# Token softmax of a Trainium2 megakernel split by blocks of 128 tokens

## Chip, core and metric

The kernel runs as one program on one core of a Trainium2 chip. The metric is the device time of an execution in microseconds (us), the median of the runs. Engines: TensorE (PE in the profile, PEld its weight loads), VectorE (DVE), ScalarE (ACT), GpSimd (POOL) and SyncE (SP), which only issues DMAs.

## What is computed

Input x is [32, 256, 128] in fp32: 32 batches of 256 tokens with 128 channels. Four layers follow, each `x = x + attention(layernorm(x)) + ffn(layernorm(x))`. The change touches only the ffn of the first, which the program calls layer 0 and the change "Layer 1". That ffn has an attention of its own, over the 16 heads of one and the same token, and then a gated sum over eight experts:

```
q = (h @ Wq + bq).reshape(b, t, H, HD)
kv = ((h @ Wdown + bdown) @ Wup + bup).reshape(b, t, H, 2 * HD)
k, v = jnp.split(kv, 2, axis=-1)
att = jnp.einsum('bthd,btgd->bthg', q, k) / np.sqrt(HD).astype(np.float32)
att = jax.nn.softmax(att, axis=-1)
out = jnp.einsum('bthg,btgd->bthd', att, v).reshape(b, t, D)
x = x + (out @ Wo + bo)
h2 = _rmsnorm(x, gamma2)
gate = jax.nn.softmax(h2 @ Wg + bg, axis=-1)
combined = jnp.einsum('btd,edf,bte->btf', h2, We, gate)
return x + combined
```

H is 16 and HD 8, so `att` has 16 x 16 = 256 scores for each token. With the tokens on the 128 partitions, the 256 tokens of a batch are two blocks b = 0 and 1, and the scores are a tile of 128 x 256 for each block. This is called the token softmax below, against the usual attention over 256 tokens, which stands beside it in every layer.

## The kernel before

Layers run one after the other. Within a layer the 32 batches are software-pipelined: a step n works on batch n+3 (statistics, norm), n+2 (projections A, scores and token softmax), n+1 (maxima M, transposed maxima T, value products and mix) and n (exponentials E, weighted values V, ffn tiles F) and n-1 (output O, Y, finish). Each engine has its own list of what it does in a step, in the order in which it does it: `ORDER` for TensorE (line 87), `SCALAR_ORDER`, `VECTOR_ORDER` and `GPSIMD_ORDER` below it. Engines are in order, so an action that waits holds up all behind it. Hand-overs are semaphores.

TensorE writes into a ring of three PSUM tiles of 1024 columns. The tiles of a step take slots 0, 1, 2, 0, ... in the order of `ORDER` (without V and Y), and a tile can be filled only when the one before it in its slot was read. So the place of a word in `ORDER` sets what it waits for. In layer 0 the words are: A0 transposed input, A1 q and k, A3 q, k, v of the token softmax, A2 values; M0 to M7 the scores of the usual attention whose maxima VectorE takes (line 1021); T0 the transposed maxima (ScalarE line 799, VectorE line 1028, both called nmT here); E0 to E7 the scores again, for the exponential on ScalarE (line 781); V0 to V7 the weighted sum of values; O0 and O1 the output, which VectorE divides by the sums (rz, line 1008, and ot, line 1012); F0 to F3 mix, its projection, x1 and the gate; F4 and F5 the experts, weighted on ScalarE (line 841); Y the sum of everything (36 matmuls into pY), which "finish" adds to the residual (line 1158).

The token softmax goes around three engines. GpSimd multiplies q and k in "products0" and "products1" (one for each block, four instructions of 128 x 512 each, line 1284). VectorE sums them in "scores0" and "scores1" (line 1033) into `att`, a tile for both blocks (its buffers are called qk and shared in the trace). "softmax_in" takes the largest score of each head (am, line 1045) and subtracts it (line 1046), for both blocks in one instruction each, 128 x 512. ScalarE's "tokens" takes the exponential (line 834). "softmax_out" sums (line 1053), inverts (line 1054) and multiplies (line 1055). GpSimd then multiplies by v in "values0" and "values1" (line 1296), having waited once, ahead of both, for line 1055:

```
pool.wait_ge(L.att_ready, m + 1)
for b in bs:
```

VectorE sums these in "mix0" and "mix1" (line 1059). Products of block 0 use one buffer (g), of block 1 another (prod), and products of scores and of values take turns in it: "products1" waits for "mix1". GpSimd's order in a step is base (lines 1260, 1262: two sums), values0, x1 (lines 1303 to 1311), lowest (line 1271), values1, products0, products1, rstd (lines 1228 to 1243) and norm (line 1252, one tensor input with two scalars for each partition). VectorE's "stats" (line 921) is what rstd waits for.

"softmax_out" is the last word of VectorE's step, so it stands between nmT of this step and O0 of the next; "softmax_in" stands ahead of M7, and "tokens" is ahead of T0 in ScalarE's list. The gate's softmax is F3 (scores, line 1101, maximum, line 1105), "router" on ScalarE (exponential, line 809), "gate" on VectorE (lines 1110, 1111) and "scale" on ScalarE.

Of the kernel before, what the change touches and what calls it, by code (L numbers as in the profile page):

```python
# [33 lines left out]
ACT = mybir.ActivationFunctionType  # L34
# [3 lines left out]
P = 128  # L38
BLK = S // P
H, HD = 16, 8  # L40
# [9 lines left out]
SCALE = float(1.0 / np.sqrt(np.float32(HD)))  # L50
# [7 lines left out]
def columns(fields):  # L58
# [26 lines left out]


ORDER = [
    "A0 O0 F0 M0 F1 A1 A3 O1 E0 M1 F2 E1 F3 M2 Y E2 V0 V1 M3 E3 M4 F4 E4 V2 V3 M5 E5 F5 E6 V4 V5 M6 E7 M7 V6 V7 "
    "A2 T0",
    "A0 O0 A1 O1 Y M0 E0 M1 E1 M2 E2 V0 V1 M3 E3 M4 E4 V2 V3 M5 E5 F0 V4 V5 F1 T0 A2",  # L90
    "A0 O0 F0 O1 A1 F1 F2 M0 F3 M1 F4 F5 M2 F6 F7 M3 E0 M4 E1 M5 E2 F8 V0 V1 M6 E3 E4 M7 E5 V2 V3 F9 T0 V4 V5 E6 "
# [10 lines left out]


SCALAR_ORDER = [
# [4 lines left out]
]  # L109
VECTOR_ORDER = [  # L110
    "O0 M0 F1 rest A3 M1 M2 F3 mix0 gate M3 finish M4 mix1 M5 scores0 stats M6 scores1 softmax_in M7 T0 "
    "softmax_out",
# [610 lines left out]
def scalar_program(nc, block, B, layer_state, full, read, dram, xres, pOZ):  # L723
    @block.scalar
    def _(act):
        for L in layer_state:
# [78 lines left out]
            def router_exp(m):  # L805
                act.wait_ge(L.router_in, m + 1)
                if l == 0:
                    for b in range(BLK):
                        t = act.activation(B.gl[:, b, :], B.gl[:, b, :], ACT.Exp, bias=B.gs[:, b:b + 1])
                else:  # L810
                    t = act.activation(B.gl[:, :, :], B.gl[:, :, :], ACT.Exp)
                t.then_inc(L.router_exp, 1)

            def gates_scaled(m):

                act.wait_ge(L.gate_sum, m + 1)
                for b in range(BLK):
                    t = act.activation(B.gl[:, b, :], B.gl[:, b, :], ACT.Copy, scale=B.r2[:, b:b + 1])
                t.then_inc(L.gate_ready, 1)
                act.wait_ge(L.gate_ready, 2 * m + 1)  # L820
                for b in range(BLK):
                    t = act.activation(B.gl[:, b, :], B.gl[:, b, :], ACT.Copy, scale=B.gs[:, b:b + 1])
                t.then_inc(L.gate_ready, 1)
# [5 lines left out]
                    read(act, L, n, "F", k - 2)  # L829
                act.activation(B.sg[:, k % 2, 0:width], tile[:, 0:width], ACT.Silu).then_inc(L.gated, 1)  # L830

            def token_exp(m, p, s):
                act.wait_ge(L.att_in, m + 1)
                act.activation(B.att[p], B.att[p], ACT.Exp, scale=SCALE).then_inc(L.att_exp, 1)

            def weighted_experts(m, b):

# [21 lines left out]
            def choice_exp(m, p, s):  # L859
# [4 lines left out]
            actions = {  # L864
                "oz": (0, lambda m, p, s: sums_out(m)), "on": (-1, lambda m, p, s: normalised(m)),
                "load": (4, load), "A0": (2, transposed), "A2": (2, values_spread), "high": (2, high), "middle": (2, middle), "T0": (1, maximum_transposed),
                "tokens": (2, token_exp), "hidden": (1, choice_hidden), "choice": (1, choice_exp),
                "scale": (0, lambda m, p, s: gates_scaled(m)), "router": (0 if l == 0 else 1, lambda m, p, s: router_exp(m))}
            for k in range(L.TE):
                actions[f"E{k}"] = (0, lambda m, p, s, k=k: exponentials(m, k))  # L870
# [13 lines left out]
def vector_program(nc, block, B, layer_state, full, read, c, w_loaded, consts_loaded, constb, constb_ready):  # L884
    @block.vector
    def _(dve):
        dve.wait_ge(consts_loaded, 2 * DMA)
        dve.tensor_copy(constb[:, :], B.staged).then_inc(constb_ready, 1)
        for L in layer_state:
# [140 lines left out]
            def token_scores(m, p, b):  # L1030

                dve.wait_ge(L.score_ready, PIECES * (2 * m + b) + PIECES)
                dve.tensor_reduce(B.att[p][:, b, :], B.prod[b].rearrange("p (a d) -> p a d", d=HD), AX.X, ALU.add)\
                   .then_inc(L.score_read, 1)

            def token_views(p):
                att = B.att[p].rearrange("p b (h g) -> p (b h) g", g=H)
                am = B.am[:, :, :].rearrange("p b h -> p (b h)")
                return att, am, am.unsqueeze(2).to_broadcast([P, BLK * H, H])

            def token_softmax_in(m, p):
                att, am, spread = token_views(p)
                chain = Chain(dve, L.token, 3, m)
                dve.wait_ge(L.score_read, 2 * m + 2)
                chain(dve.tensor_reduce(am, att, AX.X, ALU.max))
                dve.tensor_tensor(att, att, spread, ALU.subtract).then_inc(L.att_in, 1)

            def token_softmax_out(m, p):
                att, am, spread = token_views(p)
                chain = Chain(dve, L.token, 3, m)  # L1050
                chain.i = 1
                dve.wait_ge(L.att_exp, m + 1)
                chain(dve.tensor_reduce(am, att, AX.X, ALU.add))
                chain(dve.reciprocal(am, am))
                dve.tensor_tensor(att, att, spread, ALU.mult).then_inc(L.att_ready, 1)

            def token_mix(n, p, b):
                dve.wait_ge(L.value_ready, PIECES * (2 * n + b) + PIECES)
                dve.tensor_reduce(B.mix[:, p, b * D:(b + 1) * D], B.prod[b].rearrange("p (a g) -> p a g", g=H),
                                  AX.X, ALU.add).then_inc(L.value_read, 1)  # L1060
# [35 lines left out]
            def gate_in(n):  # L1096
                tile, done = full(dve, L, n, "F", 3)
                dve.wait_ge(L.r2_ready, n + 1)
                need(dve, L.gate_ready, 2 * n)
                for b in range(BLK):  # L1100
                    t = dve.scalar_tensor_tensor(B.gl[:, b, :], tile[:, b * E8:(b + 1) * E8], B.r2[:, b:b + 1],
                                                 w("bgate"), ALU.mult, ALU.add)
                t.then_inc(done, 1)
                read(dve, L, n, "F", 3)
                dve.tensor_reduce(B.gs[:, :], B.gl[:, :, :], AX.X, ALU.max, negate=True).then_inc(L.router_in, 1)

            def gate_out(n):
                chain = Chain(dve, L.router, 1, n)
                dve.wait_ge(L.router_exp, n + 1)
                chain(dve.tensor_reduce(B.gs[:, :], B.gl[:, :, :], AX.X, ALU.add))  # L1110
                dve.reciprocal(B.gs[:, :], B.gs[:, :]).then_inc(L.gate_sum, 1)
# [70 lines left out]
            if l == 0:  # L1182
                actions.update({
                    "scores0": (2, lambda m, p, s: token_scores(m, p, 0)), "scores1": (2, lambda m, p, s: token_scores(m, p, 1)),
                    "softmax_in": (2, lambda m, p, s: token_softmax_in(m, p)),
                    "softmax_out": (2, lambda m, p, s: token_softmax_out(m, p)),
                    "mix0": (1, lambda m, p, s: token_mix(m, p, 0)), "mix1": (1, lambda m, p, s: token_mix(m, p, 1)),
                    "F1": (0, x1), "F3": (0, lambda m, p, s: gate_in(m)), "gate": (0, lambda m, p, s: gate_out(m))})
            if l in (1, 2):
# [14 lines left out]
def gpsimd_program(nc, block, B, layer_state, read, c, consts_loaded, cleared, w_loaded):  # L1204
    @block.gpsimd
    def _(pool):
# [12 lines left out]
        for L in layer_state:  # L1219
# [64 lines left out]
                        pool.tensor_tensor(out, qh, kg, ALU.mult).then_inc(L.score_ready, 1)  # L1284

            def value_products(m, q, *bs):
                pool.wait_ge(L.att_ready, m + 1)
                for b in bs:
                    part = H // PIECES
                    vd = B.tok[:, q, b, 2 * D:3 * D].rearrange("p (d g) -> p d g", d=HD).unsqueeze(1)\  # L1290
                        .to_broadcast([P, part, HD, H])
                    for i in range(0, H, part):
                        ah = B.att[q][:, b, i * H:(i + part) * H].rearrange("p (h g) -> p h g", h=part).unsqueeze(2)\
                            .to_broadcast([P, part, HD, H])
                        out = B.prod[b][:, i * HD * H:(i + part) * HD * H].rearrange("p (h d g) -> p h d g", h=part, d=HD)
                        pool.tensor_tensor(out, ah, vd, ALU.mult).then_inc(L.value_ready, 1)
# [16 lines left out]
            def choose(m, q, s):  # L1313
# [11 lines left out]
                "products0": (2, lambda m, p, s: score_products(m, p, 0)), "products1": (2, lambda m, p, s: score_products(m, p, 1)),  # L1325
                "x1": (0, second_norm),
                "values0": (1, lambda m, p, s: value_products(m, p, 0)), "values1": (1, lambda m, p, s: value_products(m, p, 1)), "choose": (1, choose)}
            pool.wait_ge(L.prepared, 2 if l == 0 else 1)
            steps(in_order(GPSIMD_ORDER[l], actions))
# [167 lines left out]
```

## Time and profile before

| | before |
|---|---|
| median of 3 runs | 4065.04 us (4065.0 to 4065.48) |
| the profiled execution | 4064.93 us |
| its span, first to last instruction | 4062.8 us |
| PE busy | 3489.6 us, 86% |
| DVE busy | 2678.5 us, 66% |
| ACT busy | 1947.1 us, 48% |
| POOL busy | 1391.4 us, 34% |
| mean granted TensorE clock | 0.958 |

Busy shares are over all four layers. Layer 0 is the first 1194 us or so of the span. Rows of the timeline begin with the start in us from the start of the span and the duration; the brackets at the end give the idle time of the engine ahead of the row, and what ended it. "x4" means that four instructions of one kind are merged in a row.

### The profile page before, as it was taken

How to read it: one execution, taken by the hardware profiler on the slowest of the kernel's cores; microseconds unless marked ns; L12 is line 12 of the kernel's file. 1: busy time of each engine (PE TensorE's matmuls, PEld its weight loads, DVE VectorE, ACT ScalarE, POOL GpSimd, SP SyncE). 2: the span in 40 equal slices, each digit the busy share in tenths (PEclk: the TensorE clock that was granted, in tenths of full speed). 3: DMA queues.
4: the chain of work that ended last, by engine and by line, in shares of the span. 5: the costliest groups of instructions: out<-in, count | busy, mean ns of one | idle time of the engine just before them, and what ended most of it. 6: DMA issues, size and time to landing. Idle time of an engine off the chain costs nothing.

```text
span 4062.8 us, 77223 instructions
## 1 busy us (share of the span) xinstructions
PE 3489.6 (86%) x29188; PEld 2594.8 (64%) x29188; DVE 2678.5 (66%) x5289; ACT 1947.1 (48%) x3203; POOL 1391.4 (34%) x1677
## 2 busy tenths in 40 slices
PE   3787888888867999999599999999999997999998
PEld 2555555555546777777477777777777775777776
DVE  5777777777735656565366666666666654777775
ACT  1445545554434555555244444444444443666665
POOL 8888888888822111111100101001010002222221
PEclk8999999999988999999799999999999998999999
DMA  2111111111112222222211111111111102222221
GB/s 81 42 40 41 41 41 43 44 44 44 41 51 69 69 64 67 66 65 62 67 40 30 39 35 33 42 31 39 34 33 41 30 15 58 73 74 74 73 74 48
DMA packets 367969, 203.00 MB, mean 50 GB/s; under 512 B 26736, under 2 KB 366832, under 8 KB 367216
## 3 DMA queue, kind: packets, MB, share of 16 engines
q1 hardware_dynamic: 345072, 181.29, 16.1%
q10 hardware_dynamic: 22528, 16.79, 1.4%
q8 instruction: 233, 3.82, 0.4%
q14 instruction: 136, 1.11, 0.1%
HBM read 28.10 MB, written 16.78 MB: 11 GB/s over the span
## 4 chain that ended last, share of the span: by engine, by line
PE 62%; DVE 18%; ACT 9%; issue 7%; DMA 1%; SPq 1%; ACTq 0%; DVEq 0%; POOL 0%
PE ring L468 44%; DVE nm L1021 7%; PE pOZ L468 7%; PE pY L468 7%; ACT prob L781 2%; PE ring L568 2%; DVE xb L1072 2%; ACT g L841 1%; ACT wsel L841 1%; DVE acc L1072 1%; DVE res L944 1%; DMA x<-xres 1%; DVE nmT L1028 1%; DVE tok L966 1%; ACT sg L830 1%
## 5 line engine op out<-in xcount | busy, mean ns | idle before, releaser
L1021 DVE TENSOR_REDUCE nm<-ring 128x4 f32<-128x1024 f32 (+1 forms) x896 | 1084.9, 1218 | 360.5 <-PE ring L468 345.6
L781 ACT ACTIVATE prob<-ring 128x1024 f32<-128x1024 f32 x896 | 911.0, 1031 | 674.3 <-PE ring L468 665.4
L468 PE MATMUL ring<-KS,QS 126*128 126x256 bf16 x4096 | 612.3, 266 | 51.6 <-DVE nm L1021 21.1
L468 PE MATMUL ring<-QS,KS 128*128 128x256 bf16 (+1 forms) x4096 | 590.8, 260 | 69.5 <-DVE acc L1072 29.9
L468 PE MATMUL ring<-xnT,w_even 128*128 128x256 f32 x2304 | 550.4, 390 | 24.6 <-DVE nm L1021 18.2
L468 PE MATMUL ring<-constb_sb 128*128 128x256 bf16 x2048 | 481.0, 276 | 39.6 <-DVE nm L1021 28.3
L468 PEld LDWEIGHTS ring<-KS,QS 126*128 126x128 bf16 x4096 | 368.3, 101 | 198.1 <-issue 50.9
L468 PEld LDWEIGHTS ring<-QS,KS 128*128 128x128 bf16 x4096 | 355.0, 98 | 216.7 <-issue 73.7
L468 PEld LDWEIGHTS ring<-xnT,w_even 128*128 128x128 f32 x2304 | 436.0, 196 | 89.0 <-DVE nm L1021 27.0
L468 PE MATMUL pOZ<-prob,V 128*32 128x256 f32 (+1 forms) x8192 | 481.1, 358 | 3.7 <-ACT prob L781 3.5
L1271 POOL TENSOR_TENSOR parts<-res,parts 128x512 bf16<-128x512 f32 x128 | 148.3, 1159 | 694.0 <-ACT parts L765 694.0
L830 ACT ACTIVATE sg<-ring 128x512 f32<-128x512 f32 x320 | 177.3, 554 | 357.2 <-PE ring L468 356.8
L1120 DVE TENSOR_TENSOR g<-ring,sg 128x512 f32<-128x512 f32 (+1 forms) x256 | 168.1, 656 | 261.9 <-ACT sg L830 260.7
L1260 POOL TENSOR_TENSOR xb<-x,w_even 128x256 f32<-128x256 f32 x64 | 46.3, 724 | 807.0 <-DVE xo L1158 807.0
L468 PEld LDWEIGHTS pOZ<-prob,V 128*32 128x32 f32 x8192 | 210.6, 109 | 162.0 <-issue 76.3
L1228 POOL TENSOR_SCALAR ve<-mv 128x2 f32<-128x2 f32 x128 | 29.2, 228 | 827.9 <-issue 629.5
L468 PEld LDWEIGHTS ring<-constb_sb 128*128 128x128 bf16 x2048 | 178.9, 97 | 155.3 <-DVE nm L1021 71.6
L468 PE MATMUL ring<-xnT,w_odd 128*128 128x256 f32 (+1 forms) x960 | 244.6, 392 | 15.1 <-ACT xnT L747 15.1
L468 PEld LDWEIGHTS ring<-w_even,g 128*128 128x128 f32 x2048 | 233.5, 192 | 22.7 <-issue 13.2
L468 PE MATMUL ring<-w_even,g 128*128 128x128 f32 x2048 | 245.7, 278 | 1.1 <-ACT prob L781 1.1
L468 PE MATMUL ring<-w_even,sg 128*128 128x512 f32 (+2 forms) x512 | 182.9, 483 | 55.4 <-DVE nm L1021 40.4
L1252 POOL TENSOR_SCALAR xn<-x,mv,rstd 128x128 f32<-128x128 f32 x256 | 202.2, 798 | 16.0 <-issue 14.9
(175 smaller groups left out, 5220.6 us busy)
## 6 DMA issues: line engine op xcount, KB each, us to landing
QS<-parts SPq DMA_DIRECT2D x1152, 64.0 KB
KS<-parts SPq DMA_DIRECT2D x1152, 64.0 KB
xres<-xo SPq DMA_DIRECT2D x96, 128.0 KB, 1.9
x<-xres ACTq DMA_DIRECT2D x96, 128.0 KB, 2.0
x<-x_dram ACTq DMA_DIRECT2D x32, 128.0 KB, 2.1
QS<-nmT SPq DMA_DIRECT2D x256, 8.0 KB, 1.8
out_dram<-xo SPq DMA_DIRECT2D x32, 128.0 KB, 2.0
w_even<-w_dram SPq DMA_DIRECT2D x1, 4038.0 KB, 12.5
```

Source lines behind the costliest of these rows:

```text
L468: return pe.matmul(out, lhsT, rhs, start=start, stop=stop, skip_group_check=loose)
L568: t = pe.transpose(out, B.oz[:, r * S + b * P:r * S + (b + 1) * P], ident)
L781: act.activation(B.prob[:, k % PROBS, :], tile[:, :], ACT.Exp, scale=SCALE).then_inc(done, 1)
L830: act.activation(B.sg[:, k % 2, 0:width], tile[:, 0:width], ACT.Silu).then_inc(L.gated, 1)
L841: t = act.activation(B.weighted[b][:, e * D:(e + 1) * D], tile[:, e * D:(e + 1) * D], ACT.Copy, scale=B.gl[:, b, e:e + 1])
L944: dve.tensor_tensor(B.res[:, :, :], src, B.parts[:, q, :, 0, :], ALU.subtract).then_inc(ready, 1)
L1021: dve.tensor_reduce(B.nm[:, b, h0:h0 + heads], tile[:, :].rearrange("p (h k) -> p h k", k=keys), AX.X, ALU.max, negate=True).then_inc(done, 1)
L1072: t = dve.scalar_tensor_tensor(part, out, weight(e), part, ALU.mult, ALU.add)
L1120: dve.tensor_tensor(g, tile[:, BANK:BANK + width], B.sg[:, k % 2, 0:width], ALU.mult).then_inc(done, 1)
L1252: t = pool.tensor_scalar(B.xn[:, p, b * D:(b + 1) * D], B.x[:, s, b * D:(b + 1) * D], B.mv[:, b, 0:1], B.rstd[:, b:b + 1], ALU.subtract, A ...
L1260: t = pool.tensor_tensor(B.xb[:, s, :], B.x[:, s, :], w("bo"), ALU.add)
L1271: pool.tensor_tensor(B.parts[:, q, :, 2, :], B.res[:, :, :], B.parts[:, q, :, 1, :], ALU.subtract)\
```

## The change

The token softmax is made for each block apart. "softmax_in" becomes "in0" and "in1", "tokens" becomes "tokens0" and "tokens1", "softmax_out" becomes "out0" and "out1", each on a tile of 128 x 256 with counts of its own in the semaphores; "values0" waits for out0 and "values1" for out1. In VectorE's list out0 stands behind M5 and stats, in1 behind M7, out1 at the end of the step. mix0 moves ahead of M2, finish ahead of M3, the gate behind M3, mix1 ahead of M4, scores0 behind M4 with in0 behind it. On ScalarE "router" moves from behind E2 to ahead of it, tokens0 stands behind F5, tokens1 behind T0. On TensorE M2 and F3 change places. GpSimd's list stays.

```diff
 ORDER = [
-    "A0 O0 F0 M0 F1 A1 A3 O1 E0 M1 F2 E1 F3 M2 Y E2 V0 V1 M3 E3 M4 F4 E4 V2 V3 M5 E5 F5 E6 V4 V5 M6 E7 M7 V6 V7 "
+    "A0 O0 F0 M0 F1 A1 A3 O1 E0 M1 F2 E1 M2 F3 Y E2 V0 V1 M3 E3 M4 F4 E4 V2 V3 M5 E5 F5 E6 V4 V5 M6 E7 M7 V6 V7 "
     "A2 T0",
...
 SCALAR_ORDER = [
-    "A0 F0 high load on E0 middle F2 E1 E2 router E3 scale F4 E4 E5 F5 E6 E7 oz A2 tokens T0",
+    "A0 F0 high load on E0 middle F2 E1 router E2 E3 scale F4 E4 E5 F5 tokens0 E6 E7 oz A2 T0 tokens1",
...
 VECTOR_ORDER = [
-    "O0 M0 F1 rest A3 M1 M2 F3 mix0 gate M3 finish M4 mix1 M5 scores0 stats M6 scores1 softmax_in M7 T0 "
-    "softmax_out",
+    "O0 M0 F1 rest A3 M1 mix0 M2 F3 finish M3 gate mix1 M4 scores0 in0 M5 stats out0 M6 scores1 M7 in1 T0 out1",
...
-            def token_exp(m, p, s):
-                act.wait_ge(L.att_in, m + 1)
-                act.activation(B.att[p], B.att[p], ACT.Exp, scale=SCALE).then_inc(L.att_exp, 1)
+            def token_exp(m, p, b):
+                act.wait_ge(L.att_in, 2 * m + b + 1)
+                act.activation(B.att[p][:, b, :], B.att[p][:, b, :], ACT.Exp, scale=SCALE).then_inc(L.att_exp, 1)
...
+            def token_softmax_in(m, p, b):
+                att, am, spread = token_views(p, b)
+                chain = Chain(dve, L.token, 6, m)
+                chain.i = 3 * b
+                dve.wait_ge(L.score_read, 2 * m + b + 1)
+                chain(dve.tensor_reduce(am, att, AX.X, ALU.max))
+                dve.tensor_tensor(att, att, spread, ALU.subtract).then_inc(L.att_in, 1)
...
+            def token_softmax_out(m, p, b):
+                att, am, spread = token_views(p, b)
+                chain = Chain(dve, L.token, 6, m)
+                chain.i = 3 * b + 1
+                dve.wait_ge(L.att_exp, 2 * m + b + 1)
                 chain(dve.tensor_reduce(am, att, AX.X, ALU.add))
                 chain(dve.reciprocal(am, am))
                 dve.tensor_tensor(att, att, spread, ALU.mult).then_inc(L.att_ready, 1)
...
             def value_products(m, q, *bs):
-                pool.wait_ge(L.att_ready, m + 1)
                 for b in bs:
+                    pool.wait_ge(L.att_ready, 2 * m + b + 1)
```

## Rows read from the trace of the kernel before

**Rows 1.** the page's busy tenths of GpSimd, in 40 slices of the span
```profile
POOL 8888888888822111111100101001010002222221
```

**Rows 2.** view of line 1055, 200 to 1200 us; the second row is who waited for it
```profile
L1055 DVE TENSOR_TENSOR shared<-shared,am x14: 692/692/693, 220.7 to 1131.8; 128x512 f32<-128x512 f32 x14
  POOL g L1296: 109.4, 27
```

**Rows 3.** timeline of one step, 602 to 638 us
```profile
602.35 1.21 DVE L1021 TENSOR_REDUCE nm<-ring 128x4 f32<-128x1024 f32 x1
...
606.30 1.06 PE L468 MATMUL ring<-KS,QS 126*128 126x256 bf16 x4
...
606.75 4.92 POOL L1296 TENSOR_TENSOR g<-qk,tok 128x512 f32<-128x512 f32 x4 [3.83 <-DVE qk L1055]
...
606.97 0.42 DVE L1012 TENSOR_TENSOR ot<-ring,rz 128x256 f32<-128x256 f32 x1
...
607.54 1.19 PE L468 MATMUL ring<-w_even,sg 128*128 128x128 f32 x4 [0.19 <-DVE ot L1012]
...
620.60 0.61 PE L468 MATMUL ring<-KS,QS 126*128 126x256 bf16 x4
...
621.42 1.20 DVE L1021 TENSOR_REDUCE nm<-ring 128x4 f32<-128x1024 f32 x1
...
622.68 1.99 PE L468 MATMUL ring<-w_even,sg 128*128 128x512 f32 x4 [0.59 <-DVE nm L1021]
...
624.71 2.17 ACT L841 ACTIVATE g<-ring,gl 128x128 f32<-128x128 f32 x8 [1.09 <-PE ring L468]
...
631.33 0.23 POOL L1228 TENSOR_SCALAR ve<-mv 128x2 f32<-128x2 f32 x1
...
631.88 1.99 ACT L781 ACTIVATE prob<-ring 128x1024 f32<-128x1024 f32 x2
...
635.68 0.72 POOL L1260 TENSOR_TENSOR xb<-x,w_even 128x256 f32<-128x256 f32 x1
...
636.88 1.21 DVE L1021 TENSOR_REDUCE nm<-ring 128x4 f32<-128x1024 f32 x1
```

**Rows 4.** chain that ended last, in order of time, at the seam: start, us, what
```profile
604.55 0.41 DVE nmT L1028
604.96 0.60 DVE am L1053
```

**Rows 5.** waits, 200 to 1200 us: total, times, longest
```profile
DVE gs L1110 <- ACT gl L809: 61.4, 29, 5.4
```

**Rows 6.** groups of DVE and ACT by form, 200 to 1200 us: busy, mean ns, idle before
```profile
L1033 DVE TENSOR_REDUCE shared<-prod 128x256 f32<-128x2048 f32 x14 | 31.8, 2274 | 0.0
L1054 DVE RECIPROCAL am<-am 128x32 f32<-128x32 f32 x27 | 9.5, 353 | 0.9
L834 ACT ACTIVATE shared<-shared 128x512 f32<-128x512 f32 x14 | 8.8, 630 | 17.2 <-DVE shared L1046 17.2
```

**Rows 7.** timeline, GpSimd and DVE at the same time, at three places
```profile
110.96 1.66 POOL L1252 TENSOR_SCALAR xn<-x,mv,rstd 128x128 f32<-128x128 f32 x2
111.26 0.69 DVE L1046 TENSOR_TENSOR qk<-qk,am 128x512 f32<-128x512 f32 x1
...
636.02 0.93 DVE L1046 TENSOR_TENSOR shared<-shared,am 128x512 f32<-128x512 f32 x1
636.36 1.08 POOL L1262 TENSOR_TENSOR rt<-xn,w_even 128x256 f32<-128x256 f32 x1
...
952.02 0.72 POOL L1260 TENSOR_TENSOR xb<-x,w_even 128x256 f32<-128x256 f32 x1
952.04 1.25 DVE L1046 TENSOR_TENSOR qk<-qk,am 128x512 f32<-128x512 f32 x1
```

**Rows 8.** timeline of the first steps of the layer
```profile
85.22 4.92 POOL L1296 TENSOR_TENSOR g<-shared,tok 128x512 f32<-128x512 f32 x4 [2.55 <-DVE shared L1055]
...
115.51 0.69 DVE L1055 TENSOR_TENSOR qk<-qk,am 128x512 f32<-128x512 f32 x1
```

More of the change, by code:

```diff
@@ L866, in _ @@
                 "load": (4, load), "A0": (2, transposed), "A2": (2, values_spread), "high": (2, high), "middle": (2, middle), "T0": (1, maximum_transposed),
-                "tokens": (2, token_exp), "hidden": (1, choice_hidden), "choice": (1, choice_exp),
+                "tokens0": (2, lambda m, p, s: token_exp(m, p, 0)),
+                "tokens1": (2, lambda m, p, s: token_exp(m, p, 1)), "hidden": (1, choice_hidden), "choice": (1, choice_exp),
                 "scale": (0, lambda m, p, s: gates_scaled(m)), "router": (0 if l == 0 else 1, lambda m, p, s: router_exp(m))}
@@ L1034, in token_scores, with token_views @@
                    .then_inc(L.score_read, 1)
[L1036 to L1044, printed above, removed]
+            def token_views(p, b):
+                att = B.att[p][:, b, :].rearrange("p (h g) -> p h g", g=H)
+                am = B.am[:, b, :]
+                return att, am, am.unsqueeze(2).to_broadcast([P, H, H])
+            def token_softmax_in(m, p, b):
[3 more added lines that the diff above has]
+                dve.wait_ge(L.score_read, 2 * m + b + 1)
                 chain(dve.tensor_reduce(am, att, AX.X, ALU.max))
                 dve.tensor_tensor(att, att, spread, ALU.subtract).then_inc(L.att_in, 1)
[L1048 to L1052, printed above, removed]
+            def token_softmax_out(m, p, b):
[3 more added lines that the diff above has]
+                dve.wait_ge(L.att_exp, 2 * m + b + 1)
                 chain(dve.tensor_reduce(am, att, AX.X, ALU.add))
@@ L1184, in _ @@
                     "scores0": (2, lambda m, p, s: token_scores(m, p, 0)), "scores1": (2, lambda m, p, s: token_scores(m, p, 1)),
-                    "softmax_in": (2, lambda m, p, s: token_softmax_in(m, p)),
-                    "softmax_out": (2, lambda m, p, s: token_softmax_out(m, p)),
+                    "in0": (2, lambda m, p, s: token_softmax_in(m, p, 0)), "in1": (2, lambda m, p, s: token_softmax_in(m, p, 1)),
+                    "out0": (2, lambda m, p, s: token_softmax_out(m, p, 0)), "out1": (2, lambda m, p, s: token_softmax_out(m, p, 1)),
                     "mix0": (1, lambda m, p, s: token_mix(m, p, 0)), "mix1": (1, lambda m, p, s: token_mix(m, p, 1)),
```

## The prediction

> **What bounds the kernel now.** The page comes first: the span is 4062.8 us, and GpSimd is 8 tenths busy in the first 11 of 40 slices and 2 tenths or less after [rows 1]. Those slices are layer 0 (the diff's "Layer 1"), the only one the change touches: all else costs nothing. Next, the pace, from the view of one line: the last multiply of the token softmax, line 1055, starts at 220.7 in one step and at 1131.8 26 steps later [rows 2], so a step takes 35.04 us. I lay out one step, 34.53 us long, from the timeline [rows 3]. Time zero is the end of the last maxima (M7), 602.35 + 1.21 = 603.56; "+" numbers count from there.
>
> At the step's seam everything hangs in one chain. T0 on TensorE waits for M7's read, and VectorE idles 0.99 us until ScalarE has copied nmT. In the chain of waits its own nmT follows (+0.99 to +1.40) and then am, the first part of softmax_out [rows 4]; reciprocal and multiply stand ahead of rz and ot (ot to +3.83). F1's matmuls on TensorE wait for ot and start at +3.98; A1, A3, tok, M1, M2, F3, the 36 matmuls of Y, E2 and M3 follow with no slack. M3 is filled at +17.65, its maxima run +17.86 to +19.06. They free the slot for F4 (+19.12), whose weighting on ScalarE (+21.15) and E4 release F5. E6, V4, V5, M6 follow, then on VectorE scores1, softmax_in and M7, ended at +34.53. So the bound is a chain through three engines. GpSimd loses 109.4 us in 27 waits (4 us a step) to line 1055 [rows 2], and VectorE 61.4 us in 29 waits to the router's exponential [rows 5]. GpSimd's 4 us are not on the chain: a reduction that reads its products had no idle time before it [rows 6], and its three likes were the same. Freeing them is in itself no gain.
>
> **Durations of the halves.** A reduce costs 1.21 us for 1024 elements [rows 3] and 2.274 for 2048 [rows 6]; the straight line through both gives 0.41 to 0.42 for 256. A two-input op on 256 columns is 0.42 (ot [rows 3]). The reciprocal of 32 columns is 0.353 [rows 6], so 0.18 to 0.35 for 16; I take 0.25. The exponential of 512 columns is 0.630 [rows 6], of 1024 about 1.0 (two in 1.99 at 631.88 [rows 3]), so 0.43 for 256. With 0.03 between dependent ones, "in" costs 0.87 a block and "out" 1.16. A step has five instructions more on VectorE and one on ScalarE, all of half the size. No DMA moves: SP's queue is untouched, and nmT's two DMAs follow nmT.
>
> **The seam, first with nothing else in the way.** in1 (0.8 us) now lies after M7, inside the 0.99 idle: free. Behind it waits nmT, so if in1 ends after +0.95, all is late. tokens1 stands behind ScalarE's nmT copy and ahead of A0's copy; M0 needs that only at +2.74 [rows 3]: covered. out1 ends at +2.5, ot at +3.25 instead of +3.83, but F1 is then held by M0's matmuls on TensorE (606.30 + 1.06, +3.80): gain 0.14.
>
> **The middle.** M2 and F3 change slots. M2 waits for M1's maxima as F3 did, F3 for nothing later, and Y starts when it did: nothing. mix0 in the gap before M2 delays M2's maxima; Y is on TensorE meanwhile, cover 2 us. The router's exponential goes ahead of E2 on ScalarE, and the gate behind M3, so M3's maxima start when it is filled: gain 0.2. "finish", now ahead of M3, waits for Y, and M3's own matmuls stand behind Y: nothing.
>
> **From M3 to M7.** M3 read to +18.89. VectorE then has gate 0.30, mix1 to +21.45, M4, scores0 to +24.8, in0 to +25.7, M5 to +26.85, stats to +27.6: M4 is 2 us later than before, which M5 and E6 on TensorE have as cover because F4, E4 and F5 stand between. ScalarE: F4's weighting at +20.98; F5's is over, as in the rows (624.71 to 631.88), 7.17 later; tokens0 +28.15 to +28.6. So out0 waits 1 us for ScalarE, ends +29.78; M6, scores1 and M7 (1.22, 2.27, 1.22, each overlapping 0.08) end +34.26 in place of +34.53. Together with the seam: 34.13, a gain of 0.4 a step, if VectorE and GpSimd don't meet.
>
> **They meet.** Line 1046, two inputs from SBUF, takes 0.69 us at 111.26 beside line 1252 (one input), but 0.93 at 636.02 beside line 1260 (two inputs, from 635.68 for 0.72 [rows 3]), and 1.25 at 952.04, begun 0.02 after a 1260. It waits out the GpSimd op but for 0.14: 0.70 left costs 0.56, 0.38 left costs 0.24. Line 1262 behind it then runs 1.08 us and ends 0.49 after VectorE's op [rows 7]. Line 1055 never met one: GpSimd was waiting for it. The change takes that away. The Trainium skill, "SBUF — State Buffer", section "Who interferes with whom", says the same as a rule: a VectorE instruction with two SBUF inputs and a GpSimd one that reads SBUF lock each other out for a whole instruction. The two-input rows agree; the 0.69 beside line 1252 does not. By the rule as written one-input ops would cost too, out0 might lose up to 0.8 more in each of 29 steps, and the time would be up to 23 us above mine.
>
> Where are the products (two inputs, four in 4.92 us, so 1.22 from start to start and 1.26 each [rows 3])? GpSimd starts rstd 0.08 after the stats, +27.7; base is 4.35 later (631.33 to 635.68), values0 5.66 later, +33.34. That is 0.92 before M7's end, with no wait now. Products start at -0.92, +0.30, +1.52 after M7. in1's subtraction comes at +0.38, finds product 2 begun, waits 1.05, ends +1.85: nmT is 0.85 late. The exponential and out1's reduce and reciprocal bring the multiply 1.24 behind the subtraction. The product that waited ended 1.12 behind it (1.26 less the 0.14) and the next began 0.15 before the multiply, which waits 0.97 and ends +4.48. ot +5.2, F1 +5.35 instead of +3.98: 1.37 late. Step: 34.26 + 1.37 = 35.63, +1.1. in0's subtraction is a near tie too (3.83 after mix1, against a product starting 3.82 after it). If it loses, M5, E6 and M6 are late, M7 ends +34.75, values0 begins 0.3 before it, in1 waits 0.44, F1 is 0.77 late: 35.52, +1.0. I take +1.0: both branches give it. The bounds: below, nothing ever waits, -0.4 a step; above, each multiply and subtraction waits 1.1, and out0's multiply meets the 0.71 us op of rstd: +1.6.
>
> **Ends of the layer.** In the first steps GpSimd is the bound and waits up to 2.55 us for line 1055 [rows 8]; that goes, less some collisions: -2. In the last step the gate's 5.4 us wait [rows 5] shortens by about 1. Together -3. Seams like the one shown: 29 (from 115.5 [rows 8] to 1131.8, at 35.04). Sum: 29 x 1.0 - 3 = +26, rounded to +25 for seams where a slow clock already holds TensorE. The profiled execution took 4064.93, 0.1 from the median of 4065.04: 4090.
>
> **Rivals.**
> (a) No collisions that matter: the products do not lock as line 1260 does, or slip past. For it: line 1252 did not lock. Against: the products are the same kind of op as line 1260, only longer. 29 x -0.4 - 3 = -15: 4050. This one is faster. It decides at in1's end: before +0.95 after M7, and out1's multiply under 0.5.
> (b) Only in1's subtraction waits, the multiply slips in 0.15 us earlier than laid out. Then F1 is about 0.3 late, the step is even to +0.1: 4062 to 4068. For: 0.15 is all that separates them, and the half durations are read off lines.
> (c) More collides: in0 and out0 too, E6 and M6 late: +1.6 a step, 4108.
> (d) The change does not free GpSimd: if the stats came 2 us later than laid out, values0 would begin behind in1, and only the multiply could collide. The result is that of (b).
>
> **How the numbers follow.** Forecast 0.56; (a) 0.14; (b) and (d) 0.21; (c) 0.09. About 0.2%, 8 us, is what a measurement of this kernel can tell from no change, so (a) is faster, (b) the same, the forecast and (c) slower, with 0.01 moved from (b) to faster. The range leaves out most of (a) and (c): 4055 to 4104; the forecast's own is 4080 to 4098.
>
> **What would show it.** Right: values0 starts before or within 0.5 us of M7's end with no wait on line 1055; both-SBUF ops of 256 columns at 0.42 in some places and 0.8 to 1.5 at the seam; nmT's start over 1.3 after M7; DVE idle before M3 small; the step near 36.0 on average. Wrong: those ops at 0.42 throughout, the seam to F1 at or under 4.0, or a step under 35. Layers 1 to 3 must not change.

## The result and the profile after

The changed kernel takes 4093.34 us (median of 4, 4091.12 to 4098.28) against 4065.26 for the kernel before (4 runs beside it): a ratio of 1.007, with an interval of 1.0055 to 1.0086. That is 28 us slower; 4090 was forecast. The profiled execution is the slowest of the four, 4098.28 us; its span is 4095.8, 33 us more than the span before.

The page of the kernel after, busy time of each engine and the tenths of VectorE and GpSimd in 40 slices:

```profile
PE 3492.8 (85%) x29188; PEld 2593.2 (63%) x29188; DVE 2752.1 (67%) x5449; ACT 1960.4 (48%) x3235; POOL 1398.7 (34%) x1677
...
DVE  5888888888854565656366666666666654777775
...
POOL 8777787788732111111110110101001002222221
```

VectorE is busy 74 us longer than before. The halves explain some 25 of them: the five instructions of a step took 0.69 + 0.69 + 0.66 + 0.35 + 0.69 = 3.08 us and are now ten that take 2 x (0.42 + 0.42 + 0.42 + 0.25 + 0.42) = 3.86, in 32 steps. Most of the rest is waiting that counts as busy: the 128 subtractions and multiplies come to 65 us over 0.424 each, the 64 of the kernel before to 7 over 0.69. (The two parts add up to a little more than 74, as neighbouring instructions of an engine overlap in the profile.) GpSimd is now 7 tenths busy in slices of layer 0 where it had 8 [rows 1].

The last output of layer 0 is written at 1223.73 us of the span, before at 1193.73; the three other layers together add 3 us. From nmT's start at 120.1 to the one at 1161.9 lie 29 steps of 35.93 us; in the kernel before they took 35.04. So 29 x 0.89 = 26 of the layer's 30 us are in the steps.

The rows of three lines between 100 and 1250 us (smallest, median and largest ns, first and last start): the subtraction, the multiply and the reciprocal.

```profile
L1047 DVE TENSOR_TENSOR qk<-qk,am x30: 424/919/1558, 108.6 to 1126.9; 128x256 f32<-128x256 f32 x30
...
L1056 DVE TENSOR_TENSOR qk<-qk,am x30: 424/799/1411, 112.2 to 1128.6; 128x256 f32<-128x256 f32 x30
...
  POOL g L1297: 2.0, 1
...
L1055 DVE RECIPROCAL am<-am x60: 252/253/254, 111.9 to 1162.7; 128x16 f32<-128x16 f32 x60
```

The reciprocal has one length. The two lines with two inputs in SBUF have any from 0.42 to 1.56 us, on equal tiles. GpSimd's 109.4 us of waits for the multiply [rows 2] have become 2.0 in one wait. Now one step of the kernel after, timeline, 651 to 670 us:

```profile
653.34 1.56 DVE L1047 TENSOR_TENSOR shared<-shared,am 128x256 f32<-128x256 f32 x1
...
656.09 0.61 PE L467 MATMUL ring<-QS,KS 128*128 128x256 bf16 x4 [1.81 <-DVE nm L1021]
...
657.24 0.71 POOL L1232 TENSOR_TENSOR rstd<-ve,const_sb 128x2 f32<-128x2 f32 x1
...
657.57 0.42 DVE L1056 TENSOR_TENSOR shared<-shared,am 128x256 f32<-128x256 f32 x1
...
661.61 1.21 DVE L1021 TENSOR_REDUCE nm<-ring 128x4 f32<-128x1024 f32 x1
...
662.57 5.29 POOL L1297 TENSOR_TENSOR g<-shared,tok 128x512 f32<-128x512 f32 x4
...
663.19 0.92 DVE L1047 TENSOR_TENSOR shared<-shared,am 128x256 f32<-128x256 f32 x1
...
665.33 1.41 DVE L1056 TENSOR_TENSOR shared<-shared,am 128x256 f32<-128x256 f32 x1
...
667.04 0.42 DVE L1012 TENSOR_TENSOR ot<-ring,rz 128x256 f32<-128x256 f32 x1
...
667.61 1.19 PE L467 MATMUL ring<-w_even,sg 128*128 128x128 f32 x4 [1.17 <-DVE ot L1012]
```

M7's maxima end at 662.82, and values0 begins 0.25 before that, with no wait. This is the second branch of the forecast, in which in0's subtraction loses its tie (1.56 in place of 0.42, and TensorE idles 1.81 us ahead of E6, for M5's read). in1's subtraction takes 0.92 (0.86 was laid out), out1's multiply 1.41 (1.39), and F1 starts 4.79 after M7 (4.75). out0's multiply, the fourth of them, meets no product. It meets rstd's instruction of two columns, which also has two inputs in SBUF and 0.38 us left to run, and takes its 0.42 all the same; so at 20 places of the kernel, none over 0.43. The chain of waits of the same stretch names the place:

```profile
665.31 0.02 issue
665.33 0.04 DVE shared L1056
665.37 1.29 issue
666.66 0.35 DVE rz L1008
```

The multiply, 1.41 us with its 0.99 of waiting, stands in the chain as 0.04 and 1.29 us called "issue". The wait is no idle time in the profile; only the instruction's length gives it away. A seam of the other kind, timeline, 621 to 634 us:

```profile
621.73 0.18 DVE L921 BATCH_NORM_AGGREGATE mv<-stats 128x2 f32<-128x6 f32 x1 [0.20 <-issue]
...
622.07 0.23 POOL L1229 TENSOR_SCALAR ve<-mv 128x2 f32<-128x2 f32 x1 [1.23 <-issue]
...
627.22 1.21 DVE L1021 TENSOR_REDUCE nm<-ring 128x4 f32<-128x1024 f32 x1
627.71 5.29 POOL L1297 TENSOR_TENSOR g<-qk,tok 128x512 f32<-128x512 f32 x4
...
628.79 0.46 DVE L1047 TENSOR_TENSOR qk<-qk,am 128x256 f32<-128x256 f32 x1
...
630.48 1.39 DVE L1056 TENSOR_TENSOR qk<-qk,am 128x256 f32<-128x256 f32 x1
...
632.75 0.68 PE L467 MATMUL ring<-w_even,sg 128*128 128x128 f32 x4 [1.48 <-DVE ot L1012]
```

Here in0 had won its tie. values0 begins 0.72 before M7's end, not 0.92, and in1's subtraction slips in ahead of the second product: 0.46 where 1.47 was laid out. Only the multiply waits, and F1 starts at +4.32. In 19 of the 29 steps in0 lost (over 1.1 us), in the other 10 it won, and F1 then started at +4.28 to +4.32.

### The profile page after: what moved, and what is told of

Same layout as the page of the kernel before. It is cut to its first block, busy times and chain, and to the rows that moved or that the text cites. A ratio compares the mean times of both kernels' runs of the same rounds, so it can differ in the third digit from the quotient of the medians.

```text
span 4095.8 us, 77415 instructions
## 1 busy us (share of the span) xinstructions
PE 3492.8 (85%) x29188; PEld 2593.2 (63%) x29188; DVE 2752.1 (67%) x5449; ACT 1960.4 (48%) x3235; POOL 1398.7 (34%) x1677
## 3 DMA queue, kind: packets, MB, share of 16 engines
q8 instruction: 233, 3.82, 0.4%
## 4 chain that ended last, share of the span: by engine, by line
PE 60%; DVE 24%; issue 6%; ACT 5%; DMA 1%; SPq 1%; ACTq 0%; DVEq 0%
PE ring L467 42%; DVE nm L1021 9%; PE pOZ L467 8%; PE pY L467 7%; DVE xb L1073 2%; ACT prob L780 1%; PE ring L567 1%; DVE acc L1073 1%; DVE shared L1033 1%; DVE mix L1060 1%; DVE qk L1033 1%; DVE res L944 1%; DMA x<-xres 1%; DVE tok L966 1%; ACT sg L829 1%
```

## Experiments

Each ratio is to the kernel before, run on the same chip. "Step" is the distance of nmT's starts in the profiled execution, on the average of 29 where nothing else is said.

### Taking the collision away: am in PSUM

One operand of the four instructions moves to unused columns of a PSUM tile. Nothing else changes.

```diff
-        B.am = sb("am", [P, BLK, H])
+        B.am = pY[:, S:S + BLK * H].rearrange("p (b h) -> p b h", h=H)
```

> The changed kernel with the 32 columns of am in unused columns of the PSUM bank pY, so that subtraction and multiply of the token softmax have one SBUF input, not two; order and hand-overs stay. Theory (the loss is VectorE's two-SBUF-input ops waiting for GpSimd's two-input ops): all four ops of a step take 0.42 to 0.5 us, the step falls from 35.9 to about 34.1 to 34.3 us, 29 seams and the first steps give back 50 to 60 us: 4035 to 4045. Rival (the new order and the extra hand-overs are slow in themselves): 4085 to 4100, with the same step.

Measured: 4041.5 us (4040.11 to 4043.51), ratio 0.9938 (0.9925 to 0.9951) to the kernel before. The two lines over the whole layer, then one seam of the timeline:

```profile
L1047 DVE TENSOR_TENSOR qk<-qk,pY x30: 420/420/422, 105.9 to 1070.7; 128x256 f32<-128x256 f32 x30
...
L1056 DVE TENSOR_TENSOR qk<-qk,pY x30: 420/421/422, 108.9 to 1072.4; 128x256 f32<-128x256 f32 x30
```

```profile
625.42 1.21 DVE L1021 TENSOR_REDUCE nm<-ring 128x4 f32<-128x1024 f32 x1
625.60 4.91 POOL L1297 TENSOR_TENSOR g<-shared,tok 128x512 f32<-128x512 f32 x4
...
627.00 0.42 DVE L1047 TENSOR_TENSOR shared<-shared,pY 128x256 f32<-128x256 f32 x1
...
628.18 0.63 PE L567 MATMUL ring<-const_sb,oz 128*128 128x128 f32 x4 [0.85 <-DVE nmT L1028]
...
628.97 1.06 PE L467 MATMUL ring<-KS,QS 126*128 126x256 bf16 x4
...
630.00 1.19 PE L467 MATMUL ring<-w_even,sg 128*128 128x128 f32 x4
```

in0's, in1's and out1's instructions still start beside GpSimd's products in all but a few places (out0's beside none), and none of the four is longer than 0.422 us in either buffer. The four products take 4.91 where they took 5.29: GpSimd had waited too. The step falls from 35.93 to 34.15. So taking the collisions away gives 1.78 us a step, 52 us in 29 steps, and what is left of the change is a gain. Not all of the 1.78 need be waiting: TensorE's granted clock in the layer (200 to 1150 us) goes from 0.93 to 0.95 with it.

The same edit in the kernel before:

> The kernel before with am in the same PSUM columns, the control for the last one. Theory: only line 1046 met a GpSimd op before (0.93 in place of 0.69 us in 27 steps, ahead of M7), so 27 x 0.24 = 6.5 us are gained: about 4058. Rival (PSUM itself makes the ops faster or slower): all four lines change also where GpSimd is idle, and the time goes up to 4065 or more.

Measured: 4087.86 us in the middle of 12 runs, ratio 1.0032 (1.0008 to 1.0056), slower by 20 where a little was to be gained. Line 1046 does what was expected, 0.69 at each of its 32 places. But the runs fall in two groups, two at 4042.6 and 4046.93 with a mean granted clock of 0.965 and 0.963, ten at 4086 to 4091 with 0.953 or 0.954, and the profiled one is of the second. Its steps alternate between 35.17 and 36.51. So the theory of the collision holds for the instruction and fails for the time: something else was moved, and the clock of the two groups points to TensorE's.

### The clock, by the lengths of matmuls

To see it, I added up TensorE's matmuls of a step, from the view of groups by form between 200 and 1150 us: mean ns times the number in a step, for T0, A0, O0, mix, M and E, F1, A1, A3, F3 and the first four of Y. The group of A3 as an example, for the kernel before, the kernel after, and the kernel before with am in PSUM:

```profile
L468 PE MATMUL ring<-w_even,xnT 128*128 128x384 f32 x104 | 42.1, 531 | 0.0
```

```profile
L467 PE MATMUL ring<-w_even,xnT 128*128 128x384 f32 x108 | 50.9, 605 | 0.0
```

```profile
L468 PE MATMUL ring<-w_even,xnT 128*128 128x384 f32 x104 | 54.9, 667 | 0.0
```

The same matmul is longer where the clock is low. The sums of a step: 29.83 us before, 29.39 after, 29.21 for the changed kernel with am in PSUM, 30.56 for the kernel before with am in PSUM. Such a sum counts overlapping matmuls whole, so it gives the direction and not the price: with the clock held up (next section) the kernel before has 27.21, 2.6 less, for a step only 1.0 shorter. A1 and A3 alone would put half of the change's loss down to the clock: their eight matmuls add up to 4.57 us after and to 4.08 before. The whole sum says no, and so does the granted clock of the layer, 0.93 after and 0.92 before. After the change A1 and A3 are longer, but O0's matmuls are shorter (343 ns against 413) and F1's too (398 against 444): the low stretch begins later, it isn't larger. So no part of the change's 0.89 us a step shows as the clock's.

### What holds the clock down

In the kernel before, views by windows of 5 us show the granted clock: 1.00 until T0, 0.87 in the window in which TensorE idles 2.9 us ahead of T0, then 0.50, that is 1.2 GHz, through O0, F1, A1 and part of A3.

```profile
674.00:679.00 5.00, 4.94 (x18) 4.03 (x19) 4.54 (x11) 0.38 (x1) 3.38 (x3) 0.50 0.09 30
679.00:684.00 5.00, 4.10 (x21) 2.44 (x20) 2.77 (x4) 3.08 (x6) 4.02 (x8) 0.87 0.29 79
...
699.00:704.00 5.00, 4.41 (x39) 2.08 (x41) 3.90 (x7) 3.88 (x10) 4.45 (x9) 1.00 0.02 3
704.00:709.00 5.00, 2.08 (x23) 1.26 (x16) 4.27 (x4) 1.80 (x5) 3.70 (x5) 0.87 0.00 0
709.00:714.00 5.00, 4.29 (x19) 3.20 (x18) 4.21 (x8) 1.14 (x3) 2.27 (x2) 0.50 0.10 31
```

The columns behind the window's length are busy time and instructions of PE, PEld, DVE, ACT and POOL, then the granted clock. The next kernels fill that idle time in layer 0 with matmuls into T0's own tile, which T0 overwrites:

```diff
+                tile, filled = take(m, "T", 0)
+                if l == 0:
+                    for i in range(5):
+                        mm(tile[:, BANK:BANK + S], ident, w("experts", 0, S), loose=True)
                 last = {L.ring.at(m, "M", i)[0]: i for i in range(L.TE)}
...
                         read(pe, L, m, "M", i)
-                tile, filled = take(m, "T", 0)
```

First in the kernel before:

> The kernel before with five added fp32 matmuls of 128x256 in layer 0's step, between A2 and T0, in columns of T0's own tile that nobody reads: TensorE is busy in the 2.9 us in which it stood still. Theory (about 0.7 us of the mean step of 35.04 is TensorE's low granted clock in A1, A3 and their neighbours, which follows the idle seam): every step is like the fast ones (34.3 us or less), time 4040 to 4048. Rival (the clock's share is small, or the fill delays T0): 4060 or more.

Measured: 4044.83 us (4040.65 to 4047.95), ratio 0.9945 (0.9931 to 0.9958). Timeline of a seam:

```profile
590.20 2.32 PE L468 MATMUL ring<-w_even,const_sb 128*128 128x256 f32 x10
...
597.24 0.68 PE L468 MATMUL ring<-w_even,sg 128*128 128x128 f32 x4 [1.15 <-DVE ot L1015]
597.76 1.03 PE L468 MATMUL ring<-xnT,w_even 128*128 128x256 f32 x4
```

2.32 us of work that nobody reads (the five matmuls are ten records) make F1 0.68 us long where it was 1.19 [rows 3]. The step is 34.04 to 34.07 in all but a few places, 34.12 on the average, where it was 35.04. Granted clock of the layer: 0.99 in place of 0.92 (window 200 to 1150 us).

The same in the kernel after:

> The changed kernel with the same added matmuls. If its loss against before is all collisions, the gap of 28 us between it and the filled kernel before stays: about 4072. If half of the loss is low clock brought on by a later F1, the gap shrinks to about 10 to 15 us: 4052 to 4060, with steps of 34.3 to 34.9 us.

Measured: 4085.11 us, ratio 1.0051 (1.0037 to 1.0065), but from 4049.51 to 4094.57. The profiled execution is the fastest, and most of its steps are of the branch in which in0 wins: ten in a row of 34.00 us. Where in0 loses, a step takes 34.6 to 34.8 (once 36.55) and the one behind it 34.33. Neither outcome of the expectation came: 4085 is slower than both. The slower executions left no trace. Their mean granted clock is on record, 0.969 to 0.975 against 0.977, so a part of their 35 us is the clock's; that they run in the losing branch would give some 20, and this is argued, not shown. With one operand in PSUM the tie is gone, and so should be the spread:

> The changed kernel with am in PSUM and the added matmuls. Theory (34.13 us a step without collisions still holds some low clock; its steps at full clock were 33.1 to 33.3): 4010 to 4020, the fastest of all. Rival (the full clock gives nothing more here): 4040.

Measured: 4011.75 us (4011.22 to 4013.29), ratio 0.9865 (0.985 to 0.988): the fastest kernel of all, 1.35% under the kernel before. Its step is 33.14 us again and again, as expected, and the spread of four runs is 2 us.

### Which of the collisions costs

With the idle time filled, am of in0 and in1 alone in PSUM, or that of out0 and out1 alone:

```diff
+        B.am_in = pY[:, S:S + BLK * H].rearrange("p (b h) -> p b h", h=H)
...
                 att, am, spread = token_views(p, b)
+                am = B.am_in[:, b, :]
+                spread = am.unsqueeze(2).to_broadcast([P, H, H])
```

> The changed kernel with the added matmuls, and am in PSUM for in0 and in1 alone: the subtractions can't collide, the multiplies can. Theory (the seam's multiply, waiting for a whole product, is the price of every step; the subtractions' ties decide only whether 0.3 to 0.6 us come on top): out1's multiply 1.3 to 1.4 us, F1 0.9 us later than without collisions, step 34.0, time 4040 to 4050 with all runs close together. Rival (the subtractions carry the cost): step 33.1 to 33.4, 4012 to 4025.

Measured: 4043.03 us (4040.32 to 4044.8), ratio 0.9941 (0.9927 to 0.9954). The step is 33.80 in most places (34.07 on the average; in four of 35.4 the clock fell). Timeline:

```profile
557.25 5.09 POOL L1303 TENSOR_TENSOR g<-shared,tok 128x512 f32<-128x512 f32 x4
...
560.10 1.13 DVE L1062 TENSOR_TENSOR shared<-shared,am 128x256 f32<-128x256 f32 x1
```

> The same with am in PSUM for out0 and out1 alone: the multiplies can't collide, the subtractions can. Theory: F1 at about +2.4 after nmT as without collisions, step 33.1 where in0's tie is won and up to 34.0 where it is lost, time 4012 to 4040. Rival (the subtractions carry the cost): 34.0 us a step and more, 4040 to 4055.

Measured: 4046.25 us (4040.3 to 4050.81), ratio 0.9947 (0.9934 to 0.9961). The step is 33.90 in most places, 34.11 on the average. Timeline:

```profile
550.95 1.55 DVE L1051 TENSOR_TENSOR shared<-shared,am 128x256 f32<-128x256 f32 x1
550.95 1.26 POOL L1291 TENSOR_TENSOR prod<-tok 128x512 f32<-128x512 f32 x1
...
560.79 0.91 DVE L1051 TENSOR_TENSOR shared<-shared,am 128x256 f32<-128x256 f32 x1
```

By the steps that repeat, out1's multiply alone costs 33.80 - 33.14 = 0.66 us, in0's and in1's subtractions together 0.76. So the expectation for out0 and out1 in PSUM was missed: the subtractions carry as much as the multiply, as its rival had it, and in0 loses its tie in nearly every step once out1 no longer waits. In the second fence both start within 0.01 us, GpSimd's 1.26 is undisturbed and VectorE's is 1.13 longer: the whole product is waited out but for some 0.13.

> The kernel before with am in PSUM and the added matmuls, so that the division itself can be priced with neither collisions nor low clock, against the changed kernel with both (33.14 us a step, 4011.8). Theory: line 1046 loses its 0.24 us of waiting, 34.05 becomes 33.8 a step, time 4036 to 4042, so that the change is worth 0.65 us a step. Rival (the change is worth nothing beyond what it saves in waiting): 4012 to 4020.

Measured: 4044.95 us (4042.16 to 4048.7), ratio 0.9945 (0.9931 to 0.9958), step 33.82 apart from six steps of about 35.4 in which the clock fell after all; the time is 3 us above the expected range. Without the filled idle time ten of this kernel's twelve runs took 4086 to 4091, so there the low clock cost some 43 us; the other two, 4042.6 and 4046.93, were as fast as this. The kernel before against the changed one, both at full clock and without collisions, is 33.82 against 33.14: the change (division and moved words together) is worth 0.68 us a step.

### The other parts, one at a time

Both values together, as before, so that GpSimd again waits for the whole softmax:

```diff
-                    pool.wait_ge(L.att_ready, 2 * m + b + 1)
+                    pool.wait_ge(L.att_ready, 2 * m + 2)
```

> The changed kernel with values0 waiting for both blocks' softmax, as before: GpSimd loses its head start, and stands still when in1 and out1 run. Theory: in1 and out1 take 0.42 each, in0 still collides in most steps (1.5 us); seam losses of 0.8 to 1.4 us a step go, and the time falls by 20 to 35 us, to 4058 to 4073. Rival (GpSimd's head start is worth something and collisions are not the cost): 4093 or more.

Measured: 4051.52 us (4048.22 to 4053.82), ratio 0.996 (0.9947 to 0.9973), step 34.34. Timeline, the seam and the subtraction of in0 before it:

```profile
764.86 1.57 DVE L1047 TENSOR_TENSOR shared<-shared,am 128x256 f32<-128x256 f32 x1
...
774.72 0.42 DVE L1047 TENSOR_TENSOR shared<-shared,am 128x256 f32<-128x256 f32 x1
...
776.41 0.43 DVE L1056 TENSOR_TENSOR shared<-shared,am 128x256 f32<-128x256 f32 x1
776.91 4.93 POOL L1297 TENSOR_TENSOR g<-shared,tok 128x512 f32<-128x512 f32 x4 [2.78 <-DVE shared L1056]
```

GpSimd gives away 2.78 us again, and the kernel is 42 us faster than the change, more than the 20 to 35 expected. in0 still meets products in most steps; the seam meets none. So of the change's parts it is the hand-over for each block that does the harm.

The moved words alone, in the kernel before:

```diff
-"... F2 E1 F3 M2 Y ..."   "... E1 E2 router ..."   "... M1 M2 F3 mix0 gate M3 finish M4 mix1 M5 scores0 stats M6 ..."
+"... F2 E1 M2 F3 Y ..."   "... E1 router E2 ..."   "... M1 mix0 M2 F3 finish M3 gate mix1 M4 scores0 M5 stats M6 ..."
```

> The kernel before with the moved words alone (mix0, M2 and F3, finish, gate, router, mix1, scores0), and the token softmax undivided, in its old place. Theory: the router's wait of 2.0 us on VectorE goes, M3's maxima start 0.2 us earlier, nothing else: 4057 to 4061. Rival (mix1 and scores0 ahead of M5 make M5, E6 and M6 late): 4070 or more.

Measured: 4072.0 us (11 runs, 4068.32 to 4073.14), ratio 1.0009 (1.0001 to 1.0018), the step 35.12. The expected gain did not come; the order costs 4 us, barely clear of the noise, and the time is in the rival's range. TensorE's sum is 30.43 us a step against 29.83, so a gain of the size laid out may be hidden behind the clock. This order wasn't tried with the idle time filled, and the rival's late M5 is not ruled out.

in0 behind M5, so that it and out0 lie elsewhere against the products:

```diff
-    "... mix1 M4 scores0 in0 M5 stats out0 M6 scores1 M7 in1 T0 out1",
+    "... mix1 M4 scores0 M5 in0 stats out0 M6 scores1 M7 in1 T0 out1",
```

> The changed kernel with in0 behind M5 instead of ahead of it, no other edit: in0's subtraction comes 1.2 us later against GpSimd's four products, when the fourth ends. Theory (the lost tie in in0 makes M5, E6 and M6 late, 0.5 us in two steps of three): in0 takes 0.43 to 0.7 us throughout, E6's wait for M5 goes, 10 to 15 us gained: 4078 to 4084. Rival (in0's tie is covered by TensorE and ScalarE, only the seam counts): 4090 to 4096.

Measured: 4090.68 us (4087.48 to 4093.49), ratio 1.0058 (1.0044 to 1.0072). The subtraction is down to 0.54 to 0.58 in nearly all places, the time isn't: steps of 35.07 and 36.61 alternate, and TensorE's sum is 30.48. What the tie gave back, the low clock seems to have taken, as in the kernel before with am in PSUM. That is argued: the rival, that in0's tie is covered, forecast this very time. Against it speaks the filled kernel, in which the tie did count (34.00 against 34.6 to 34.8).

## Why the prediction came out

**The mechanism held.** An instruction of VectorE with two inputs in SBUF waits out a product of GpSimd's that has begun. In the branch in which in0 loses, the waits were laid out from rows of an instruction of another length [rows 7] to within 0.06 us (0.92 for 0.86, 1.41 for 1.39, in0's 1.56 for 1.53); they vanish with one operand in PSUM, and the time follows (4041.5). Rival (a) is out by the lengths, (d) by values0's start; of (c), in0's subtraction did collide, out0's multiply didn't. One sign of being right was missing: nmT was to start over 1.3 us after M7 and started at +1.20, or at +0.99 where in0 won. The delay was on F1's side, in the multiply. The Trainium skill, "SBUF — State Buffer", section "Who interferes with whom", has the lock as a rule; the trace agrees for two-input products, and it also agrees that an operand in PSUM frees the instruction (0.420 us). Beside rstd's instruction of two columns, though it reads two inputs from SBUF, out0's multiply stayed at 0.42 at 20 places, so there the rule as written and the trace differ, and the cost that it might have brought did not come. What sets that instruction apart from the products (its size, its operation) no run separates.

**The two terms were both too small, and cancelled.** That the forecast is within 4 us of the time is in part luck. Without collisions I had 34.13 us a step, and 34.15 was measured with am in PSUM; that these agree is chance too. I counted it as a gain of 0.4 against the step of 34.53 that I had laid out, and applied it to steps of 35.04 on the average. Against those it is 0.89. The collisions were 1.5 (35.63 - 34.13), measured 1.78. So +1.1, taken as +1.0, came out as +0.89. The step that failed in the gain is the seam's 0.14: F1 was to be held by M0's matmuls to +3.80, but without collisions it started 3.37 after M7, since O0's matmuls ahead of M0 took 0.63 and M0 itself began at +2.34, not at +2.74. The +2.74 came from a step in which O0 was longer, with a granted clock of 0.81 between 604 and 606 us; timeline of the kernel before, 602 to 610 us:

```profile
605.11 0.96 PE L568 MATMUL ring<-const_sb,oz 128*128 128x128 f32 x4 [0.85 <-DVE nmT L1028]
```

At full clock the kernel before has its F1 2.99 after nmT and the changed one with am in PSUM 2.37: 0.62. That is no clock effect, and it is most of the whole gain at full clock, 34.05 against 33.14.

**The branches are not equal.** I took in0's tie as indifferent. "Both branches give it" is a step of the prediction that failed. With the idle time filled the winning branch is 34.00, no slower than the kernel before at 34.05, and the losing one 34.6 to 34.8. That the time came near the forecast does not show the branches equal: with the idle time not filled, the kernel in which in0 hardly waits (in0 behind M5) took 4090.68 too, with a low clock in its place. What broke it is 0.2 us: in the rows from 621.73 on, rstd starts 0.16 behind the stats and M7 ends 6.52 behind them, where I had 0.08 and 6.66. So values0 begins 0.72 ahead of M7's end and not 0.92, and in1's subtraction goes first. So rival (b), told the other way round (the multiply waits, the subtraction doesn't), is what 10 of the 29 steps did. A tie of 0.01 us, 3.83 against 3.82 in my own layout, should have been priced in both ways for the rest of the step; that one and the same kernel, with the idle time filled, took 4049.51 and 4094.57 may be its price.

**The ends of the layer** were -3 and came out as +4. The last step gave 1.5 as expected (1). But the first seam is 6.0 us later than before (120.05 for 114.08), not 2 earlier. With am in PSUM it is at 115.26, so 4.8 of the 6 are collisions, priced at "some" in the prediction; the rest is the order, which puts mix1 and in0 ahead of M4 and M5 where GpSimd is the bound. Timeline of the kernel after, 64 to 75 us:

```profile
66.86 2.29 DVE L1060 TENSOR_REDUCE mix<-prod 128x128 f32<-128x2048 f32 x1 [1.06 <-POOL prod L1297]
...
74.50 2.32 DVE L1047 TENSOR_TENSOR shared<-shared,am 128x256 f32<-128x256 f32 x1
```

VectorE idles for the product that mix1 needs, with the maxima behind it, and in0 waits through two products. I had looked only at GpSimd's waits [rows 8] and not at who now waits for GpSimd.

**The middle.** The gate's wait of 61.4 us [rows 5] is gone from VectorE's waits, and the order alone brought no gain that can be measured. The 0.2 was not seen, and not ruled out either.

**The rounding for a slow clock** ("+25 for seams where a slow clock already holds TensorE") pointed at the right thing without a price. The filled kernel puts one on it: 21 us of the kernel before.

## What to carry to other kernels

Handing work over earlier starts another engine earlier, and what that engine does then lies beside instructions that had been alone. Before dividing such a step, list the VectorE instructions with two inputs in SBUF and mark which GpSimd work the new order puts beside them; moving one small operand to PSUM took the whole cost away here (35.93 to 34.15 us a step) and turned a loss of 0.7% into a gain of 0.6%. In the kernel before, which had little to gain by it, the same edit lost 20 us, so such an edit is measured and not assumed. When a small edit shifts a pipeline by more or less than its own work, compare the lengths of the same matmuls in both profiles, over a whole step and not at one place, before telling a story about waits.

## What the hardware showed that was not expected

- **A small instruction with two inputs did not lock.** GpSimd's products (128x512) held VectorE's two-input instructions for all but some 0.13 us of what was left of them; its instruction of 128x2 with 0.36 to 0.67 us left did not hold the multiply (0.424 to 0.432 us at 20 places), nor did its norm, with one tensor input and 0.50 left, hold the subtraction (0.69 at 111.26 [rows 7]).
- **The lock takes no turns.** VectorE's subtraction of 0.42 us took 2.32 at 74.50, and out1's multiply once 2.34 (with am of the subtractions in PSUM), longer than the 1.13 that one product costs: GpSimd's next product went ahead of the one that was waiting. At other places VectorE got in between two products.
- **Idle time ahead of a seam is paid behind it.** 2.32 us of matmuls without use, in 2.9 us of idle time, gave 21 us (about 34.1 for 35.04 a step), with a granted clock of 1.00 at the seam shown (590 to 605 us) where it had been 0.50.
- **One kernel can have two times by its clock.** The kernel before with am in PSUM ran at 4042.6 and at 4086 to 4091 in one series, with mean granted clocks of 0.963 to 0.965 and of 0.953 to 0.954. In the profiled one, of the slower group, the pattern is reached early in the layer and then repeats: alternating steps of 35.17 and 36.51. The faster group left no trace, and what chooses between the two is open.
